# Padding stored one batch early and twice as long, late vector work moved behind the last scatters, and 34 spare products in a kernel of attention and routed experts

### Which function is being tuned?

```python
x = x + attention(layernorm(x))            # causal, rotary positions, one head of 128
x_flat = layernorm(x).reshape(-1, 128)     # 4096 tokens
w, ind = top_k(x_flat @ Wr, 2)             # 8 experts
w = softmax(w)
for e in range(8):                         # ce: weight of expert e for each token, 0 if not taken
    h = gelu(x_flat @ W1[e] + b1[e])       # 128 -> 512, erf form
    out += ce[:, None] * (h @ W2[e] + b2[e])
x = x + out
```

### What does the change do?

- The number of rows seen up to batch 14 is read one batch early. From it the padding of each expert is placed, now 512 rows (two copies of the 256-row tile) from there on. The first scatter of the last batch waits until all eight stores have landed, since it writes over part of them.
- TensorE multiplies 34 spare products of 256 columns, with results that nobody reads, once the last `slots` scatter has been written by GpSimd.
- The low parts of W2 are made by VectorE after that same event.
- The four additions of the low choice wait until the last `ybuf` scatter has been written.
- Four of the eight result stores are issued by SyncE in place of ScalarE.

```diff
-REGION = TOK + TR
+REGION = TOK + 2 * TR
@@ sync
-            sp.wait_ge(tab, 1)
+            sp.wait_ge(tail_ok, 1)
             for e, r in enumerate(load_registers(sp, tail_i[:], (E - 1) * REGION + TOK)):
-                sp.dma_start(slots[bass.ds(r, TR), :].rearrange("(p a) w -> p (a w)", a=RA),
-                             padt[:, e].rearrange("p a w -> p (a w)")).then_inc(st_tail, 16)
+                sp.dma_start(slots[bass.ds(r, 2 * TR), :].rearrange("(t p a) w -> p t (a w)", t=2, a=RA),
+                             padt[:, e].rearrange("p a w -> p (a w)").unsqueeze(1).to_broadcast([P, 2, RA * ROW])
+                             ).then_inc(st_tail, 16)
...
+            for g in range(1, HIGHS, 2):
+                tiles = slice(IN_HIGH * g, IN_HIGH * (g + 1))
+                sp.wait_ge(out_ok, g + 1)
+                sp.dma_start(ov[:, tiles, :], osum[:, tiles]).then_inc(st_out, 16)
@@ tensor
+                if isinstance(i, int) and c - 3 == B - 2:
+                    pe.wait_ge(seen_next_ok, B - 1)
+                    nc.tensor.matmul(ps_early, ones_b, seen[:, (B - 1) % 2, 0, :], start=True, stop=True).then_inc(early_mm, 1)
...
+            pe.wait_ge(scat_written, 1)
+            for _ in range(WARM):          # WARM = 34
+                mm = nc.tensor.matmul(bank[0][:, 0:TR], whl[:, 0, 0:P], whl[:, 0, 0:TR], start=True, stop=True)
+            mm.then_inc(warm_mm, 1)
+
             pe.wait_ge(tab, TAB_STEPS)
@@ vector
+            def tail_starts():
+                dve.wait_ge(early_mm, 1)
+                nc.vector.tensor_tensor(tail_i[:], ps_early[0:1, :], cf_sb[0:1, CF_BASE:CF_BASE + E],
+                                        ALU.add).then_inc(tail_ok, 1)
...
+                    if c - 3 == B - 2:
+                        tail_starts()
...
-            nc.vector.tensor_tensor(tail_i[:], ps_cnt[0:1, :], cf_sb[0:1, CF_BASE:CF_BASE + E], ALU.add).then_inc(tab, 1)
...
-            for n in range(sum(map(len, WEIGHT_STEPS.values())), 2 * E):
+            dve.wait_ge(scat_written, 1)
+            for n in range(E, 2 * E):
                 weights_low(n)
...
+            dve.wait_ge(y_written, 1)
             for g in range(LOWS):
@@ scalar
-            for g in range(HIGHS):
+            for g in range(0, HIGHS, 2):
@@ gpsimd, scatter
                 if (a, k) == (0, 0):
+                    if isinstance(i, int) and c == B - 1:
+                        pool.wait_ge(st_tail, 16 * E)
...
+                last = isinstance(i, int) and (c, a, k) == (B - 1, NT - 1, TOPK - 1)
                 nc.gpsimd.indirect_dma_start(
                     slots, bass.IndirectOffsetOnAxis(slot[:, par, a, k:k + 1], 0),
-                    rows[:, par, a, :], None).then_inc(scat[par], 16)
+                    rows[:, par, a, :], None, **({"engine_sem": scat_written} if last else {})).then_inc(scat[par], 16)
@@ gpsimd, scatter_y: the last one likewise with y_written
```

More of the change, by code:

```diff
@@ L194, in block_kernel @@
         ps_cnt = bank[1][:, 0:E]
+        ps_early = bank[2][:, 0:E]
         ps_wvo = bank[6][:, 0:C]
@@ L282, in block_kernel @@
         res0 = sem("res0")
+        scat_written = sem("scat_written")
+        warm_mm = sem("warm_mm")
+        early_mm = sem("early_mm")
+        tail_ok = sem("tail_ok")
         cnt_mm = sem("cnt_mm")
@@ L302, in block_kernel @@
         low_ok = sem("low_ok")
+        y_written = sem("y_written")
         out_ok = sem("out_ok")
@@ L365, in block_kernel @@
         TAB_STEPS = 23
+        WARM = 34
         block = ctx.enter_context(nc.Block())
@@ L449, in _ @@
                 load_results(1, slice(IN_HIGH * g, IN_HIGH * (g + 1)), ld_high[g])
+            ov = out.rearrange("b (a p) c -> p (b a) c", p=P)
+            for g in range(1, HIGHS, 2):
+                tiles = slice(IN_HIGH * g, IN_HIGH * (g + 1))
+                sp.wait_ge(out_ok, g + 1)
+                sp.dma_start(ov[:, tiles, :], osum[:, tiles]).then_inc(st_out, 16)
             sp.wait_ge(st_out, 16 * HIGHS)
@@ L955, in _ @@
             dve.wait_ge(cnt_mm, 1)
-            nc.vector.tensor_tensor(tail_i[:], ps_cnt[0:1, :], cf_sb[0:1, CF_BASE:CF_BASE + E], ALU.add).then_inc(tab, 1)
-            nc.vector.tensor_scalar(cnt_i[:], ps_cnt, float(TR - 1), None, ALU.add).then_inc(tab, 1)
+            nc.vector.tensor_scalar(cnt_i[:], ps_cnt, float(TR - 1), None, ALU.add).then_inc(tab, 2)
             dve.wait_ge(tab, 2)
@@ L1291, in scatter_y @@
                     pool.wait_ge(ys_ok, this)
+                    last = isinstance(i, int) and (c, a) == (TILES - 1, RA - 1)
                     nc.gpsimd.indirect_dma_start(ybuf, bass.IndirectOffsetOnAxis(dest[:, c % EU, a:a + 1], 0),
-                                                 ys[:, c % 3, a, :], None).then_inc(st_y[c % EU], 16)
+                                                 ys[:, c % 3, a, :], None, **({"engine_sem": y_written} if last else {})
+                                                 ).then_inc(st_y[c % EU], 16)
             def estep(i, c, _):
```

### Where does the old version spend its time?

One profiled execution on the slowest core, in us unless ns is written; L12 is line 12 of the kernel. 1 busy time (PEld: TensorE's weight loads), 2 busy tenths in 40 slices (PEclk: granted clock), 3 DMA queues, 4 the chain that ended last, 5 costly groups with the idle time before them and its releaser, 6 DMA issues.

```text
span 292.0 us, 8265 instructions
## 1 busy us (share of the span) xinstructions
PE 213.9 (73%) x2113; PEld 187.5 (64%) x2114; DVE 229.2 (78%) x983; ACT 165.7 (57%) x481; POOL 174.8 (60%) x169
## 2 busy tenths in 40 slices
PE   0778875888888888653028999999999999995000
PEld 0557764677777677542026989898998989994000
DVE  4338999999999999977936879788787878889052
ACT  3225764666666666655407777776777777863000
POOL 6001165776776677787500777777777778777500
PEclk9999999999999999955558999999999999999555
DMA  7999001111111111111723564444334343272199
GB/s 219 290 350 294 9 20 39 40 37 37 47 37 37 46 40 43 44 48 47 192 45 57 86 110 102 105 99 109 86 94 97 89 94 86 62 264 108 47 290 282
DMA packets 49829, 30.87 MB, mean 106 GB/s; under 512 B 35369, under 2 KB 42930, under 8 KB 49810
## 3 DMA queue, kind: packets, MB, share of 16 engines
q1 hardware_dynamic: 40608, 18.94, 25.9%
q0 software_dynamic: 4544, 9.48, 10.0%
q10 hardware_dynamic: 4658, 2.23, 2.6%
HBM read 11.90 MB, written 13.61 MB: 87 GB/s over the span
## 4 chain that ended last, share of the span: by engine, by line
issue 29%; DVE 28%; POOL 16%; PE 10%; DMA 10%; ACT 3%; POOLq 1%; SPq 1%; DVEq 1%; ACTq 0%
POOL ybuf L1292 13%; DVE st L650 4%; DVE rope_a L711 4%; DMA ybuf<-ys,dest 3%; DVE rope_b L711 3%; DMA slots<-rows,slot 2%; DVE nmax L726 2%; DMA wf<-ybuf 2%; POOL slots L1261 2%; DVE x_sb L741 2%; DVE rows L751 1%; DVE topi L782 1%; DVE qkT L720 1%; POOL rstd L1248 1%; PE bank L612 1%
## 5 line engine op out<-in xcount | busy, mean ns | idle before, releaser
L1292 POOL DMA_INDIRECT ybuf<-ys,dest x78 | 88.4, 1133 | 42.5 <-issue 23.9
L1204 ACT ACTIVATE hid<-bank,b1c 128x256 f32<-128x256 f32 x156 | 61.2, 475 | 39.9 <-PE bank L614 39.2
L1261 POOL DMA_INDIRECT slots<-rows,slot x64 | 64.3, 1005 | 25.1 <-issue 20.1
L632 PE MATMUL bank<-whl,hhl 128*128 x312 | 57.9, 220 | 0.0
L633 PE MATMUL bank<-whl,hhl 128*128 x312 | 57.6, 219 | 0.0
L631 PE MATMUL bank<-whl,hhl 128*128 x312 | 57.5, 220 | 0.0
L612 PE MATMUL bank<-xtT,whl 128*128 128x256 f16 x156 | 43.3, 278 | 14.5 <-DMA xtT<-slots 13.0
L1038 DVE SCALAR_TENSOR_TENSOR hhl<-hid,hhl 128x1024 f16<-128x1024 f32 x39 | 47.8, 1226 | 1.3
L613 PE MATMUL bank<-xtT,whl 128*128 128x256 f16 x156 | 43.3, 277 | 0.0
L614 PE MATMUL bank<-xtT,whl 128*128 128x256 f16 x156 | 43.3, 277 | 0.0
L1036 DVE TENSOR_SCALAR hhl<-hid 128x1024 f16<-128x1024 f32 x39 | 27.1, 696 | 19.8 <-ACT hid L1204 19.1
(11 more groups left out here) (139 smaller groups left out, 475.3 us busy)
## 6 DMA issues: line engine op xcount, KB each, us to landing
wf<-w SPq DMA_DIRECT2D x1, 2048.0 KB, 9.6
wf<-ybuf SPq DMA_DIRECT2D x4, 512.0 KB, 6.0
wf<-ybuf SPq DMA_DIRECT2D x8, 256.0 KB, 5.4
out<-x_sb ACTq DMA_DIRECT2D x8, 256.0 KB, 4.7
ybuf<-ys,dest POOLq DMA_INDIRECT x78
slots<-padt SPq DMA_DIRECT2D x8, 133.0 KB, 3.7
slots<-rows,slot POOLq DMA_INDIRECT x64
slots<-padt SPq DMA_DIRECT2D x1, 931.0 KB, 6.0
```

The source lines that it names most:

```text
L632: nc.tensor.matmul(ps, hh, lo, start=False, stop=False)
L1204: op = nc.scalar.activation(hid[:, c % 2, k, :], ps_h[c % 2][k], ACT.Gelu, bias=b1c[:, bass.ds(e, 1), k], scale=1.0 / (XS * WS))
L1261: nc.gpsimd.indirect_dma_start(slots, bass.IndirectOffsetOnAxis(slot[:, par, a, k:k + 1], 0), rows[:, par, a, :], None).then_inc(scat[par] ...
L1292: nc.gpsimd.indirect_dma_start(ybuf, bass.IndirectOffsetOnAxis(dest[:, c % EU, a:a + 1], 0), ys[:, c % 3, a, :], None).then_inc(st_y[c % E ...
```

### How fast was the old version?

| | |
|---|---|
| time, median of 3 runs | 296.17 us (295.01 to 296.75) |
| the profiled execution's own time | 293.97 us |
| its span in the trace | 292.0 us |
| busy: PE, VectorE, ScalarE, GpSimd | 213.9, 229.2, 165.7, 174.8 us |
| scatters of `slots` rows, x64 | 1005 ns mean, 64.3 us |
| scatters of `ybuf` rows, x78 | 1133 ns mean, 88.4 us |
| one of the 8 stores of padding | 133.0 KB, median 3.7 us from issue to landing |
| a `slots` scatter of the chain, 119.75 us, start of its writing to landing | 2.29 us |
| the last `slots` scatter, 143.12 us, the same | 4.71 us |
| first tile's up products (12 of 256 columns) | from 151.26 us, one each 0.21 us |
| the same products from 155 us on | one each 0.11 us |
| first down products | 157.95 us |

### What was predicted before the run?

Between the stages, GpSimd's last scatters and their landing set the first read; GpSimd's back-to-back scatters carry a later start through. Sum +3.1 − 0.9 − 1.5 = +0.7 us: 296.9 us, between 294.3 and 299.4.

### Did it help?

Run time went up by 1.3%.

The changed kernel took 298.41 us, the kernel before 294.44 us on the same chip (medians of 12 runs each). The ratio is 1.0128, with a 95% interval of 1.0091 to 1.0165: slower by 1.3%, or 3.8 us. The profiled execution took 297.72 us, its span is 295.9 us, against 292.0 us before.

The account below looks back on a forecast made before the run.

Parts of the forecast that it names:

- The mechanism of the reads: Between the stages: the last batch's scatters must wait for the earlier padding stores, so the reads start 3.1 us later.
- The step that failed: Padding before the last batch's scatters: 2.1 MB issued near 134.7 us, at about 250 GB/s, lands near 144.7.
- the 5.7 us gained: Padding between the stages: stored once batch 14 is counted, at 132.76 us, about 5.7 us earlier than before.
- The spare products: Second stage's start: first tile's twelve products take 1.3 us in place of 2.7, partly hidden by reads; counted −0.9 us.
- The late additions: Second stage's end: without VectorE's additions beside the scatters, the last scatter comes 1.5 us earlier; additions fit the high-load wait.
- The split result stores: End of the kernel: result stores are bound by transfers, so splitting them gives nothing.
- The moved low parts of weights: Between the stages: the moved weights still end before they are needed; no term in the sum.

### Why was the prediction near in time and far too small in the change?

The forecast was 296.9 us, +0.7 us and so no change within half a per cent. The time, 298.41 us, lies within the range of 294.3 to 299.4, but the kernel is slower by 1.3% (1.0091 to 1.0165 as a ratio), 3.8 us. That the time came near is in part luck: the forecast stood on 296.17 us for the kernel before, the median of 3 runs, and 12 runs gave 294.44; from there +0.7 us gives 295.1, which is 3.3 us short. In the profiles the terms add up to +3.9 us in place of +0.7: the first read came 1.7 us later than foreseen, the scatters of results saved 1.1 us less, and the end took 0.4 us more.

**The main cause** is the padding. It moves twice the bytes, 2.2 MB, and stands ahead of the last batch's scatters, so GpSimd is idle for 7.7 us and the second stage's first read starts at 152.8 us in place of 148.0. With the padding alone put back as it was (256 rows, stored after the count of all batches, with no wait ahead of the last batch's scatters), the kernel took 291.03 us against 293.96 us before the change, ratio 0.992 (0.988 to 0.996). With the new padding and its wait as the only change it took 300.83 us, ratio 1.027 (1.020 to 1.033).

**The mechanism of the reads** was foreseen: the new stores are issued earlier, the last four scatters must wait for them, and the reads start later than before. **The step that failed is its size.** The prediction let the padding be issued from about 134.7 us and land near 144.7, its bytes at about 250 GB/s, for +3.1 us. It was issued at 133.97, took 12.4 us in place of 10, and landed at 146.34, and the reads started 4.83 us later. The rate was near: the DMA engines moved 266 and 222 GB/s from 135 to 145 us. But the forecast let the last byte's time stand for the landing, and the first issue's for the first byte: 0.9 us pass from the first issue to the first byte and 0.9 us from the last byte, at 145.46, to the landing, and the traffic thins out before it ends, to 137 GB/s from 144 to 145 us. From first issue to last landing, 2.18 MB in 12.4 us are 176 GB/s. With 768 rows in place of 512 the wait of GpSimd grew from 7.71 to 11.59 us, 3.9 us for 1.09 MB, so more volume goes at 281 GB/s, and by estimate some 4.6 us come on top whatever the volume (12.4 less 2 × 3.9). The old stores gave a warning: 1.09 MB, first issue at 139.84, and the last scatter beside them landed at 147.8, 8 us later. (The 134.7 us was itself at odds with the 5.7 us gained that the prediction names: 139.84 less 5.7 is 134.1.)

**Volume and order both cost.** With 512 rows stored at the old point, without the wait, and the rest of the change kept, the ratio was 1.0018 (0.998 to 1.006), between 0.992 for 256 rows there and 1.0128 for the change. So the doubled volume costs about 2.9 us (1.0018 less 0.992) and the wait ahead of the scatters about 3.2 us more, each give or take some 1.7 us by the intervals. In the profiles the volume makes the first read 3.5 us later and the wait a further 1.35 us; a further 1.9 us with the wait stand in the scatters of results (112.2 us in place of 110.9) and the end (18.4 in place of 17.8), and their cause stays open. Issuing 5.4 us earlier than at that point does not pay for four scatters of 1.26 us each and a landing, all of which now come behind the padding.

**The spare products**, foreseen at −0.9 us: from the first read to the first down product it took 9.03 us in place of 9.95, −0.92. The size agrees by luck, since the account that was given, a gain of the clock in part hidden by the reads of the next tiles, leaves out a wait for the spare products themselves. They start when the last scatter is written, and that is now late: they held the first tile 0.6 us (3.61 us from read to first product, against 3.01 where they ended in time). With the old padding, where they ended before the tile came, it took 8.44 us, −1.5. The kernel without them took 298.11 us, with the same ratio of 1.0128, so their net gain is below what the runs resolve.

**The late additions**, foreseen at −1.5 us: in the profiled execution the scatters of results took only 0.42 us less in all, and the end 0.42 us more. The scatters did become short again (0.95 to 1.01 us in place of 1.42 and 1.97). But GpSimd waited 1.75 and 0.81 us for rows that ScalarE could not write until earlier scatters had landed beside the low loads, one of them in 7.64 us; before it had one such wait, of 0.98 us, behind a landing of 6.63 us. Over the profiled kernels the term was about right: 112.6, 112.5 and 113.7 us from first to last result scatter with the additions in their old place, 112.2, 110.7, 111.5, 111.0 and 110.9 us with them late, 1.7 us apart in the mean, from one profile each. The timed run of the changed kernel with the additions in their old place was too uncertain to tell (1.0131, 1.001 to 1.025). The Trainium skill, "SBUF — State Buffer", section "SBUF: two separate sides", says that VectorE and GpSimd share one pair of ports as an exclusive lock, which VectorE takes when it reads two inputs from SBUF, against a GpSimd operation that reads SBUF too. The lengthened scatters beside two-input additions agree with it: 1.71 and 1.97 us where 0.96 is usual. The additions end at 283.1 us and, as foreseen, fit into the wait for the high loads; the last of these took 6.72 us to land in place of 6.21, which accounts for the longer end.

**The split result stores** were said to give nothing, and the end shows no gain: 18.43 us from the last result scatter to the end, against 18.01 before.

**The moved low parts of weights** were said to end before they are needed. With the padding as before they cost nothing that shows. With the new padding the move is worth about 1 us: where the padding was the only change, VectorE still made the low parts beside the first scatter behind the wait, which took 2.07 us in place of 0.96. In the changed kernel they ran from 151.4 to 156.3 us, and the first tile's products at 156.44 waited for the spare products, not for them.

Open: the changed kernel's runs spread over 5 us (296.54 to 301.54), those of the kernel before over 3.2 us. Some longer runs have a lower mean clock (0.874 at 300.78 us, 0.892 at 300.51, against 0.916 at 297.72), and in the profile of the changed kernel without spare products the clock fell to half from 49.5 to 56.3 us, in the first stage, and the padding was issued 2.0 us later. The spare products took 5.20 us in one profile and 6.79 in another that started alike, and this shifts the first tile by 1.6 us; whether it makes the spread was not shown, and the kernel with neither spare products nor late additions spread over 4.2 us too.

### What carries over to other kernels?

Before a transfer is moved ahead of dependent work, work out when it lands, with the time before its first byte and after its last added to volume over rate, and compare that with the time at which the dependent work is ready: here the work was ready at 138.9 us (when GpSimd fell idle) and the transfer landed at 146.3. A store that must be twice as large to be early can lose more than its place gains, above all where the work behind it is a serial chain of its own. Try the parts of a bundle apart: without the padding the rest of this one was worth 0.8%, and the padding hid it.

### What did the runs show of the hardware?

- The granted clock stayed at full through 1.8 us without products (149.2 to 151.0 us, padding as before) and was back at half after 5.1 us (512 rows at the old point). In the first case the first tile's products ran at full clock from their start, in the second they began at half as if there had been no spare ones.
- In five profiles the same 34 spare products took 5.20, 5.65, 5.75, 6.67 and 6.79 us, as the clock rose from half to full at a different point among them.
- Eight stores of 266 KB, in pieces of 1,064 bytes, were issued in 7.30 us, where eight of 133 KB took 3.99 us: single issues grew from 0.33 to as much as 1.9 us once the DMA engines were full. With the engines at a share of 1 they moved 222 to 266 GB/s in windows of 5 us. The Trainium skill, "DMA: Bandwidth & Descriptors", section "Specifications", has some 358 GB/s as the limit of a core to HBM; these stores stayed below it, and the stretch of low loads (512 KB each) had 334 GB/s in the window from 260 to 265 us before the change.
